# Layer 1's tail: add and statistics for each head behind its division, or for all heads later

**Profiler page.** One profiled execution on the slowest core, in us unless ns is written; L12 is line 12 of the kernel. 1 busy time (PEld: TensorE's weight loads), 2 busy tenths in 40 slices (PEclk: granted clock), 3 DMA queues, 4 the chain that ended last, 5 costly groups with the idle time before them and its releaser, 6 DMA issues. The chain is left out here.

```text
span 2402.7 us, 31074 instructions
## 1 busy us (share of the span) xinstructions
PE 2190.3 (91%) x10845; PEld 1350.4 (56%) x10845; DVE 1757.3 (73%) x3217; ACT 993.9 (41%) x1393; POOL 461.2 (19%) x290
## 2 busy tenths in 40 slices
PE   3889999899999999999999999989999899999784
PEld 3774655657465574645657465565746556564431
DVE  2457777878777787877777777787877778787675
ACT  2553533535343362524435353453535336353210
POOL 1110121313112130311313122131311213030001
PEclk9999999999999999999999999999999999999887
DMA  2211010020111002010210201002020100200000
GB/s 66 71 36 53 27 62 27 27 77 30 63 35 62 27 28 71 27 62 28 65 41 27 70 28 62 27 30 76 28 70 28 62 27 27 70 31 32 1 18 18
DMA packets 54111, 103.05 MB, mean 43 GB/s; under 512 B 4799, under 2 KB 37570, under 8 KB 53954
## 3 DMA queue, kind: packets, MB, share of 16 engines
q1 hardware_dynamic: 53888, 100.94, 12.6%
q10 hardware_dynamic: 66, 0.01, 0.0%
HBM read 84.17 MB, written 16.78 MB: 42 GB/s over the span
## 5 line engine op out<-in xcount | busy, mean ns | idle before, releaser
L795 PE MATMUL f_n_ps<-f_qs,f_hb 128*65 128x512 f32 x2048 | 936.4, 610 | 16.4 <-DVE f_qs L1113 15.4
L1113 DVE SCALAR_TENSOR_TENSOR f_qs<-f_ub,f_V,f_mT 128x1024 f32<-128x1024 f32 x512 | 646.6, 1322 | 36.9 <-ACT f_ub L942 27.9
L795 PEld LDWEIGHTS f_n_ps<-f_qs,f_hb 128*65 128x65 f32 x2048 | 280.6, 141 | 581.1 <-issue 510.2
L1042 DVE TENSOR_TENSOR f_pT_lo<-f_t_ps,f_pT_hi 128x1024 fp32r<-128x1024 f32 x128 | 156.1, 1220 | 285.3 <-ACT f_pT_hi L900 285.3
L947 ACT ACTIVATE f_nT<-f_n_ps 65x1024 f32<-65x1024 f32 x64 | 65.4, 1021 | 624.4 <-PE f_n_ps L795 624.4
L1295 POOL TENSOR_TENSOR f_rstd<-f_var,half 128x8 f32<-128x8 f32 x32 | 82.3, 2571 | 1066.9 <-DVE f_var L1016 1066.9
L707 PE MATMUL f_e_ps<-f_hT_hi,f_ahT_hi 128*128 128x512 f32 x512 | 244.7, 478 | 5.3 <-DVE f_ahT_lo L1037 3.1
L912 ACT ACTIVATE f_ps<-f_ps,f_nm 128x1024 f32<-128x1024 f32 x128 | 147.4, 1152 | 202.9 <-DVE f_nm L1053 202.7
L1305 POOL TENSOR_SCALAR f_off<-f_adj 128x1024 bf16<-128x1024 uint32 x128 | 189.0, 1477 | 196.8 <-PE f_e_ps L711 138.5
L1053 DVE CUSTOM_DVE_ANT_0 f_ps<-f_e_ps,f_pos 128x1024 f32<-128x1024 f32 x128 | 156.0, 1219 | 94.9 <-issue 54.4
L707 PE MATMUL f_e_ps<-f_hT_lo,f_ahT_hi 128*128 128x512 f32 x512 | 207.6, 406 | 0.0
(11 more groups left out here) (131 smaller groups left out, 2824.7 us busy)
## 6 DMA issues: line engine op xcount, KB each, us to landing
f_adj<-in_adj SPq DMA_DIRECT2D x128, 512.0 KB, 3.3
f_xs<-in_x SPq DMA_DIRECT2D x16, 1024.0 KB, 6.5
out<-f_y SPq DMA_DIRECT2D x16, 1024.0 KB, 8.8
wa<-in_L_gnn_W SPq DMA_DIRECT2D x4, 64.0 KB, 2.2
aT<-in_L_gnn_a SPq DMA_DIRECT2D x4, 1.0 KB, 2.2
attn_rows<-in_L_gnn_a_src ACTq DMA_DIRECT2D x1, 5.0 KB
attn_rows<-in_L_gnn_a_dst ACTq DMA_DIRECT2D x1, 5.0 KB
rows<-in_L_gnn_bias ACTq DMA_DIRECT2D x1, 1.0 KB
```

The costliest lines, as they stand in the source:

```text
L795: last = pe.matmul(n_ps[0:E + 1, half_, :], hb[:, j, h, :], qs[u % Q_RING][:, half_ * 512:(half_ + 1) * 512], start=(j == 0), stop=(j == R ...
L1042: dve.tensor_tensor(pT[1][:].rearrange("p j i -> p (j i)"), flat(t_ps[:]), pT[0][:].rearrange("p j i -> p (j i)"), ALU.subtract).then_inc( ...
L1113: dve.scalar_tensor_tensor(qs[u % Q_RING][:], ub[h], V[:, j, h:h + 1], mT[p][:, j, :], ALU.max, ALU.mult)\
```

**Old kernel.**

| what | value |
|---|---|
| median of 3 runs | 2407.67 us (2406.95 to 2408.7) |
| profiled execution, its own time | 2404.53 us |
| its span in the profile | 2402.7 us |
| granted TensorE clock, mean | 0.965 |
| TensorE matmul (PE) busy | 2190.3 us, 91% |
| VectorE (DVE) busy | 1757.3 us, 73% |
| ScalarE (ACT) busy | 993.9 us, 41% |
| GpSimd (POOL) busy | 461.2 us, 19% |
| one head's division, product over 512 columns (L1125), x64 | mean 691 ns |
| `add1`, 2048 columns (L1131), x16 | mean 2388 ns |
| statistics of 64 columns (L1137), x512 | mean 210 ns, overlapping |

**Reference program.**

```python
h = jnp.maximum(_layernorm(x, axis=-1), 0.0)                 # layer 1's input
h = jnp.einsum('bnd,hde->bhne', nodes_embed, W)              # 4 heads of 64, "projected features"
...
attention = jax.nn.softmax(weight, axis=-1)
dst = jnp.einsum('bhij,bhje->bhie', attention, h) + bias[None, :, None, :]
out = jax.nn.relu(dst) + h
mu = out.mean(axis=-1, keepdims=True)
var = out.var(axis=-1, keepdims=True)
out = (out - mu) / jnp.sqrt(var + EPS) * ln_gamma + ln_beta  # per head, over 64 features
x = x + out                                                  # heads side by side
```

**Patch.**

`head` now also applies the ReLU, adds the head's 64 projected features for all eight row tiles (512 columns) and takes the eight statistics of that head. `add1` and `tail_stats` are gone from tiles 1 and 2. The semaphore for y counts heads, not graphs.

```diff
--- before.py
+++ after.py
@@ -918,7 +918,7 @@
 
             def copy_hw(g, rows):
                 if 0 in rows:
-                    need(act, S["y_ready"], g)
+                    need(act, S["y_ready"], g * H)
                     need(act, S["hbias_ready"], g)
                 for r in rows:
                     need(act, S["pj_ready"], g * R + r + 1)
@@ -1125,17 +1125,13 @@
                 dve.tensor_tensor(y[:, :, h * E:(h + 1) * E].rearrange("p (a r) e -> p a r e", a=2), num()[:, :, :, 0:E],
                                   ninv[:].rearrange("p (a r) -> p a r", a=2).unsqueeze(3).broadcast_to([P, 2, 4, E]), ALU.mult)\
                     .then_inc(S["head_done"], 1)
-
-            def add1(g):
-                need(dve, S["head_done"], g * H + H)
-                dve.scalar_tensor_tensor(y[:], y[:], 0.0, hw[:, :, 0:D], ALU.max, ALU.add).then_inc(S["y_ready"], 1)
-
-            def tail_stats(g, rows):
-                if 0 in rows:
-                    need(dve, S["y_ready"], g + 1)
-                for i in range(rows[0] * H, (rows[-1] + 1) * H):
-                    last = dve.bn_stats(hst[:, i, :], y[:, i // H, (i % H) * E:(i % H + 1) * E])
-                if R - 1 in rows:
+                mine = slice(h * E, (h + 1) * E)
+                need(dve, S["head_done"], g * H + h + 1)
+                dve.scalar_tensor_tensor(y[:, :, mine], y[:, :, mine], 0.0, hw[:, :, mine], ALU.max, ALU.add).then_inc(S["y_ready"], 1)
+                need(dve, S["y_ready"], g * H + h + 1)
+                for r in range(R):
+                    last = dve.bn_stats(hst[:, r * H + h, :], y[:, r, mine])
+                if h == H - 1:
                     last.then_inc(S["tail_step"], 1)
 
             def tail_variance(g):
@@ -1210,10 +1206,6 @@
                         head(g - 1, r - 5)
                     if do2 and r == 0:
                         head(g - 2, H - 1)
-                    if do2 and r == 1:
-                        add1(g - 2)
-                    if do2 and r == 2:
-                        tail_stats(g - 2, range(4, R))
                     if do2 and r == 3:
                         tail_norm(g - 2)
                         tail_gamma(g - 2)
@@ -1239,8 +1231,6 @@
                         rest_of_p(n)
                     if do1 and r == 0:
                         shifted(g - 1, mv1, rstd1, shift1, S["rstd1_ready"], S["sh1_ready"])
-                    if do2 and r == 1:
-                        tail_stats(g - 2, range(0, 4))
                     if do0 and r == 1:
                         rest_of_p(n)
                     if do2 and r == 2:
```

**Effect.** The edit cost 2.6% of the run time.

The changed kernel took 2468.95 us (2467.78 to 2474.87), 2.6% or 61 us longer than before: ratio 1.0259, 95% interval 1.0241 to 1.0276. The profiled execution spans 2468.0 us with a mean granted clock of 0.953 (before 0.965). VectorE's busy time hardly moved, 1769.1 us after 1757.3.

A forecast was written before the change was run, and what follows sets the result against it. The prediction took TensorE to bound the kernel (2190 of 2403 us busy). +3.0 us in 14 passes, 42 us, less 4.6 for the last tail, gave +37; +10 for the clock led to 2455 us, range 2425 to 2482 us.

The forecast's parts named there:

- Bound by TensorE, with VectorE in front at few points: TensorE bounds the kernel, 2190 of 2403 us busy; only three repeated waits touch the change: 31.6, 20.2, 18.2 us.
- 1.9 us behind each division: VectorE behind each of four divisions: eight statistics about 1.05 us, an add of 0.69 us, two hand-overs, together 1.9 us.
- Heads 0 and 1 had slack: Behind heads 0 and 1 the additions cost nothing: VectorE later idles and TensorE meets the products in time.
- +1.9 and +1.8 us a pass of TensorE's wait: Per graph: +1.9 us before the scaling of the next graph's features (head 2), +1.8 before the rest of p (head 3).
- 0.7 us back from the earlier inverse root: Inverse root starts about 0.7 us earlier against TensorE; the head maxima follow it: -0.7 us a pass.
- 4.6 us back from the last graph's tail: The last graph's tail, with nothing beside it, gives 4.6 us back.
- The clock, taken at half a chance and 10 us: Low-clock stretches behind two lengthened waits: up to +3 us a graph, 1.5 less if the maxima wait loses its own; half: +10.
- the sum without the clock: Whole run: +3.0 us in 14 passes, 42 us, less 4.6 us for the last graph's tail: +37 us.
- the queues absorb both additions: Rival: neither addition delays TensorE; only the earlier root and shorter last tail remain, 2393 us; chance of faster 0.04.

**Why the prediction was right: two additions to TensorE's waits, and a slow clock behind both.**

**The main cause.** The change puts 1.9 us of VectorE's work, an add and eight statistics, behind each head's division. Head 2's then stand ahead of the scaling of the next graph's transposed features at the pass's end, and head 3's ahead of the low part of layer 0's transposed probabilities in tile 0, which TensorE's weighted sum in tile 1 needs. VectorE has no slack ahead of either, and TensorE waits for both: 20.2 us became 44.8 us over the run, and 18.2 us became 41.0 us. Behind the longer waits TensorE's granted clock was low in most passes, which cost almost as much again. With the same instructions, but head 2's part behind the scaling and head 3's in tile 1, the kernel took 2389.9 us, 0.6% less than before, where the change took 2.6% more. With head 2's part alone left in its bad place it took 2427.7 us, with head 3's alone 2415.1 us.

**Bound by TensorE, with VectorE in front at few points: right.** VectorE's busy time rose only from 1757.3 to 1769.1 us, yet the kernel lost 61 us; the waits that grew by more than 4 us were the two that had been named.

**1.9 us behind each division: right.** After head 3's product of 0.69 us started, VectorE reached its next work 2.48 us later instead of 0.60 us, 1.88 us more: an add of 0.69 us and eight statistics of 1.11 us, with starts 0.73 us apart. Heads 0 and 1 had slack, as forecast: with both of their parts still directly behind the division, the kernel with the other two moved was faster than before.

**+1.9 and +1.8 us a pass of TensorE's wait: right, slightly high.** Over the run the wait at the end grew by 24.6 us, 1.76 us for each of 14 passes. The one before tile 1's weighted sum grew from 0.96 to 2.69 us in a middle pass, 1.73 us; the run's total of 22.8 us is a little less than 14 times that, as three short waits elsewhere under the same name disappeared. The wait before the weighted sum is marked "issue" in both profiles. That it is VectorE's doing had been read from the order of work, and moving head 3's part to tile 1 shows it: the wait fell back to 17.0 us.

**0.7 us back from the earlier inverse root: right in kind, 0.6 us in size.** VectorE's wait for the root fell from 2.55 to 1.78 us, and TensorE's for the maxima from 2.23 to 1.66 us. That the 6.4 us of work taken out of tiles 1 and 2 gain nothing more fits the trace: VectorE now idles there, 2.03 us where it was 0.61 us before one and the same step of tile 2.

**4.6 us back from the last graph's tail: right.** From the last division's first step to the scaling by the inverse root took 16.32 us before (2369.47 to 2385.79) and 11.68 us after (2439.51 to 2451.19).

**The clock, taken at half a chance and 10 us: the mis-sized term.** The prediction priced a low-clock stretch at 1.5 us, allowed two new ones a pass and one lost (in tile 4, behind the wait for the head maxima), and took half of the net, +10 us. The price was nearly right: the stretches made what follows longer by 1.7 us at the end and by 1.6 us on average at the weighted sum (2.33 us in the pass shown). The chance was far too low. The stretches came behind tile 1's wait in 11 of 14 passes and behind the end's in 13, with a granted clock of 0.52 and 0.72 in the pass shown; the one in tile 4 came in two of 14 passes after eight. With products filling the waits, which leaves them about as long, the two stretches were gone and the kernel took 2440.0 us, ratio 1.014. So the clock's net share is about 28 us. As a second estimate, the time missing from full clock rose from 84 us (0.035 of 2402.7) to 116 us (0.047 of 2468.0), 32 us more. The waits with what was given back are then about 34 us (0.014 times 2405), for which the sum without the clock was +37. So the forecast of 2455 us was 14 us low because the clock's term was some 18 us too small, while the rest was some 3 us too large; 2469 lay within 2425 to 2482.

That the shorter wait for the maxima took tile 4's stretches away is not shown. At the same wait of 1.66 us they came in five of 14 passes with the waits filled (the kernel of 2440.0 us), and in six with both parts moved.

The Trainium skill, "TensorE: Matmul & The Clock Gate", section "What's actually happening", has the array at 1.2 GHz by default and says that activity releases it to 2.4 GHz. By that rule, the trace agrees: idle waits of 2.7 us were followed by 0.52 and 0.72 in the pass shown, and the same waits filled with products by full speed in all 14 passes.

**The rivals.** That the queues absorb both additions (2393 us) fell with the two longer waits. That the split into heads costs time by itself fell with the reordered kernel's 2389.9 us.

**What stays open.** The two bad places are not additive: 37.8 us (2427.7 - 2389.9) and 25.2 us (2415.1 - 2389.9) make 63 us, while the change lies about 77 us above the reordered kernel (1.0259 times 2404.3 is 2466.6). Low-clock stretches at the end and in tiles 1 and 4, over the 14 passes, numbered 26 with both parts badly placed, 16 with head 2's alone, 12 with head 3's alone and 6 with neither. That is four more than the single places add up to, an estimated 7 us at 1.7 us each. Where the other half comes from, and how the stretches of one place depend on the other, was not settled.

**What to carry to other kernels.**

Before moving work directly behind its producer, look at what stands behind it in that engine's queue: if the next instruction that another engine waits for starts with no idle before it, every moved microsecond is that engine's wait. Here 1.9 us in such a place cost 1.8 to 2.7 us a pass, and the same work later, ahead of an idle of 2 us, cost nothing that the runs show. When a wait of TensorE grows from 1 us to nearly 3 us, count the slow products behind it too: here they were almost half of the loss. Their number mattered more than the price of one stretch.

**What the runs showed of the hardware.**

- Waits of TensorE of 0.6 to 1.0 us before tile 1's weighted sum and at the pass's end in the kernel before were followed by full speed in all 14 passes, those of 2.4 to 2.7 us in the changed one by low-clock stretches (1.2 GHz) in 24 of 28 places. The same wait does not always bring one: a wait of about 2.7 us before tile 1's weighted sum was followed by products of 1.11 to 1.20 us in three passes.
- In between the outcome differed by place. Behind the wait for the head maxima in tile 4 the clock was low in eight of 14 passes when most of these waits were 2.2 us, and in two to seven of 14, by kernel, when most were 1.7 us. Behind waits of 1.7 us before tile 1's weighted sum it stayed full in all five cases.
- 1.89 us of products whose results nobody reads, inside each wait of 2.8 us, were enough to keep the products behind it at full speed, and saved 1.2% of the time.
- A filling of 18 short bf16 instructions in place of eight fp32 ones brought a new wait of 2.0 to 2.4 us marked issue in tile 0 of five passes, and 20 us more (2459.7 against 2440.0 us). It went away with the number and kind of instructions; its cause was not found.
